# A recommendation tower on one core: one more gathered table, an earlier split look-up, and the second Gram of a block moved to its end

## The chip, the cores and the metric

The kernel runs on one core of one Trainium2 chip. The metric is the device time in microseconds (us) of one execution. Before the change it is 358.69 us, the median of 3 runs (357.91 to 358.98).

## What is computed

A batch of 2048 samples goes through 26 embedding tables of 128 columns, a matrix of pairwise products, and three dense layers. Cut to what matters:

```
e  = stack([tbl_f[ids[:, f]] for f in range(26)])      # 2048 x 26 x 128
sd = einsum('bfd,bd->bf', e, dense)                    # each item with the dense features
ss = einsum('bfd,bgd->bfg', e, e)                      # each item with each other item
z  = concat([dense, sd, upper_triangle(ss), dense])    # 607 columns
h  = relu(z @ W_top1 + b_top1)                         # 512
h  = relu(h @ W_top2 + b_top2)                         # 256
y  = h @ W_top3                                        # 1
```

Everything is fp32. Fifteen of the tables have 1000 or 1250 rows, ten 12500 and one 125000 (with the drawn sizes).

## The kernel before

**Tiling.** The 2048 samples are 16 tiles of 128 (T = 2 tiles make a block, so S = 8 blocks of 256 samples). In what follows the first tile of a block is called a and the second b.

**Two ways to fetch a row.** Ten tables of 1000 rows ("LOOKED") lie whole in SBUF, and a row is picked by TensorE: DVE compares the ids of a pair of tables with the row numbers (`compare_ids`, eight instructions for the eight chunks of 128 rows), which makes a one-hot matrix, and TensorE multiplies the table's chunk by it (`look_up`). To run at the fast fp32r rate without loss the table is kept in two parts, `table_hi` (ACT rounds it, `table_high`) and `table_lo` (what is left, DVE, `table_low`). So a pair costs 2 tables x 8 chunks x 2 parts = 32 matmuls of 256 columns. Before these parts exist, the first block looks up in the raw fp32 table (`look_up_raw_pair`), which the profile also shows as 32 matmul records per pair. The other 16 tables, and in some blocks the tenth of the ten, are gathered by indirect DMAs that POOL issues one after another (`rows`, four "quads" of four tables per tile; `last_rows` for the tenth table), and TensorE turns the gathered rows over with transposes (`turn(s, i, k)`: block, tile of the block, quad). A block in which the tenth table is gathered is called a block of nine looked-up tables; before, these are blocks 1, 3, 5 and 7.

**Per tile after that.** ACT copies all looked-up and turned items into `eT`; `gram` makes the 27 x 27 products of each sample (256 matmul records of 27 columns per tile); DVE transposes and packs the triangle (`features`); TensorE turns it over (`turn_feats`), ACT copies it (`feats_out`, into `featsT`), then `layer1` (4 x 4 matmuls), ACT's ReLU (`h1_out`), `layer2`, and DVE's `last_layer`.

**What sets the order.** There is no scheduler. Each engine's order is the order of its code, and semaphores tie them. TensorE's order in a block is `any_block(s)`, one body that is run 8 times by a loop on the chip (`pe.Fori`, with `pe.If(s > 0)` around what the first block leaves out): pairs 0 to 3 with the last tile's features and quads 0 to 2 of tile a between them, the last pair, quad 3, layer 1 of the block before's tile b, Gram a, quads 0 and 1 of b, layer 2 of the block before's b, quad 2 of b, features a, quad 3 of b, layer 1 of a, Gram b, layer 2 of a, and back to the top of the loop. The first block's pairs 0 to 3 stand ahead of the loop, in raw form. In the first block ACT and DVE also make the two parts of the tables, in PSUM places that Gram, layers and look-ups use later (`LOW_ORDER`, `LOW_AT`), so Gram and features wait for that.

POOL runs freely ahead: it waits for a quad's turn two tiles back before it overwrites the quad.

Of the kernel before, what the change touches and what calls it, by code (L numbers as in the profile page):

```python
# [44 lines left out]
def dlrm_tower_kernel(nc, dense_columns, ids, id_columns, tables, W_top1, b_top1, W_top2, b_top2, W_top3, y):  # L45
# [28 lines left out]
    RAW_PAIRS = 4  # L74
# [4 lines left out]
    LOW_ORDER = (8, 9, 0, 1, 2, 3, 4, 5, 6, 7)  # L79
    LOW_AT = (0, 1, 0, 1, 0, 1, 2, 1, 2, 1)  # L80
# [31 lines left out]
    with ctx:  # L112
# [62 lines left out]
        row_of_ok = sem("row_of_ok")  # L175
        w1s_ok = sem("w1s_ok")
# [6 lines left out]
        extra_in = sem("extra_in")  # L183
        turned = sem("turned")
# [99 lines left out]
        def _(pool):  # L284
# [6 lines left out]
            def gather_extra(s):  # L291

                if s > 1:

                    pool.wait_ge(looked_up, PAIRS * (s - 2) + PAIRS)
# [25 lines left out]

        @block.tensor
        def _(pe):
# [20 lines left out]
            def look_up_pair(s, q):  # L344
# [6 lines left out]
                pe.wait_ge(lo_ok, NM)  # L351
# [3 lines left out]
            def look_up(q, h):  # L355
                j = 2 * q + h
                for c in range(VC):
                    pe.matmul(lk[q % 2][:, h, :], table_hi[:, j, c, :], onehot[q % HOT][:, c, BS * h:BS * h + BS],  # L358
# [6 lines left out]
            def last_pair(s):  # L365

                q = PAIRS - 1
                pe.wait_ge(looked_copied, PAIRS * s + q)
                of_block = len(range(q % HOT, PAIRS, HOT))
                pe.wait_ge(onehot_ok[q % HOT], VC * of_block * s + VC * (q // HOT + 1))  # L370
# [10 lines left out]
                with pe.If(s % 2 < 1):  # L381
# [32 lines left out]
            def layer1(t, i):  # L414

                pe.wait_ge(h2_taken, t + 1)
                for m in range(M1):
# [20 lines left out]
            def any_block(s):  # L438

                with pe.If(s > 0):  # L440
                    for q in range(RAW_PAIRS):
# [14 lines left out]
                turn(s, 1, 2)  # L456
# [3 lines left out]
                turn(s, 1, 3)  # L460
# [20 lines left out]
            layer1(N - 1, 1)  # L481
# [3 lines left out]
        def _(act):  # L485
# [53 lines left out]
            table_high(4)  # L539
            table_high(5)  # L540
            looked_out(0, 1)
            items_out(0, 0)
            for j in range(6, NM):
                table_high(j)
            looked_out(0, 2)
            items_out(0, 1)
            for n in range(4):
                high_for_low(n)
# [3 lines left out]
            high_for_low(5)  # L552
            dense_out(0)
            dense_out(1)
            looked_out(0, 4)
            items_out(0, 3)

# [8 lines left out]
            items_out(1, 3)  # L566
            h1_out(0, "h1a", (0, 1))
            h1_out(0, "h1b", (2, 3))
            for s in range(1, S):
# [12 lines left out]
                items_out(b, 1)  # L582
                items_out(b, 2)
                feats_out(a)
                items_out(b, 3)
                dense_out(b)
                h1_out(a, "h1a", (0, 1))
                h1_out(a, "h1b", (2, 3))
            feats_out(N - 1)
# [4 lines left out]
        def _(dve):  # L594
# [70 lines left out]
            dve.wait_ge(w1s_in, 16)  # L665
            dve.wait_ge(w1d_in, 16)
            dve.tensor_tensor(w1s, w1s, w1d, ALU.add).then_inc(w1s_ok, 1)
            for n in range(5, NM):
# [5 lines left out]
            for s in range(1, S):  # L674
                a, last_b = T * s, T * s - 1
                features(last_b)
                last_layer(a - T)
# [9 lines left out]
                if s + 1 < S:  # L687
                    compare_ids(s + 1, 1)
            features(N - 1)
            last_layer(N - 2)  # L690
# [39 lines left out]
```

## Time and profile before

| what | value |
|---|---|
| median of 3 runs | 358.69 us |
| the profiled execution | 358.95 us, of which the span from first to last instruction is 357.2 us |
| PE (TensorE matmul) busy | 341.4 us, 96% of the span |
| DVE busy | 267.3 us, 75% |
| POOL busy | 251.8 us, 71%, without its gaps of 0.3 us between gathers |
| ACT busy | 113.4 us, 32% |
| mean granted TensorE clock | 0.995 |

The span is what the profile can explain; 1.75 us lie around it. "Busy" of PE is modelled, since matmuls are pipelined: one 256-column matmul is shown with 0.28 us, but they start 0.12 us apart. How long TensorE's work takes is therefore read from starts, and from the chain of waits, not from durations. PEld is the weight load of the same matmul, PEldq the sequencer that hands both out (register, branch and semaphore instructions; not counted as busy). In the profile "issue" means that the engine had nothing handed to it.

### The profile page before, as it was taken

The numbers are of one execution on the slowest core, as the hardware profiler recorded it, in microseconds if no ns is written. First come the engines' busy times: TensorE is split into PE (matmuls) and PEld (weight loads), VectorE is DVE, ScalarE is ACT, GpSimd is POOL, SyncE is SP. The second block draws the span as 40 slices with busy tenths as digits, with TensorE's granted clock in tenths as the row PEclk, the third lists the DMA queues.
The fourth block names the chain that finished last, engine by engine and source line by source line (L and its number), as shares of the span: only waits on it lengthen the run. The fifth ranks groups of instructions, "written<-read, shape, count | busy, mean of one in ns | idle before, by whom it ended". The sixth has DMA issues, their size and how long they took to land.

```text
span 357.2 us, 14298 instructions
## 1 busy us (share of the span) xinstructions
PE 341.4 (96%) x6296; PEld 319.4 (89%) x6296; DVE 267.3 (75%) x508; ACT 113.4 (32%) x221; POOL 251.8 (71%) x271
## 2 busy tenths in 40 slices
PE   7999877999999999999999999999999999999996
PEld 6788866999889988999889989899889998899985
DVE  2999698999958958599666968399767987483321
ACT  2466751123402233124312224033222324023321
POOL 5777777777777777777777777777777777777300
PEclk9999989999999999999999999999999999999999
DMA  5999224245332342324331442323332432312100
GB/s 206 375 369 258 85 57 97 73 117 122 82 88 76 87 118 62 84 82 111 89 89 51 112 118 57 88 81 99 101 92 56 110 94 77 88 51 54 41 1 4
DMA packets 20399, 36.66 MB, mean 103 GB/s; under 512 B 6205, under 2 KB 9149, under 8 KB 20380
## 3 DMA queue, kind: packets, MB, share of 16 engines
q0 software_dynamic: 8448, 17.32, 18.6%
q1 hardware_dynamic: 11932, 19.12, 18.2%
q8 instruction: 8, 0.13, 0.2%
q14 instruction: 11, 0.09, 0.1%
HBM read 36.41 MB, written 0.01 MB: 102 GB/s over the span
## 4 chain that ended last, share of the span: by engine, by line
PE 91%; issue 3%; ACT 3%; DMA 2%; DVE 1%; SPq 0%; DVEq 0%
PE lk L358 18%; PE lk L360 18%; PE gm L401 14%; PE mx L424 13%; PE lk L339 8%; PE mx L434 8%; PE tp L389 7%; PE mx L419 4%; DMA table_raw<-in_tbl_dram 2%; ACT eT L516 2%; PE mx L411 1%; ACT featsT L523 1%; DVE gram_i L624 0%; PE lk L379 0%; ACT eT L505 0%
## 5 line engine op out<-in xcount | busy, mean ns | idle before, releaser
L317 POOL DMA_INDIRECT rows<-in_tbl_dram,ids_sb x256 | 243.5, 951 | 79.5 <-issue 76.5
L619 DVE TENSOR_SCALAR onehot<-idb,row_of 128x513 fp32r<-128x513 int32 x296 | 195.1, 739 | 21.4 <-PE lk L360 15.2
L358 PE MATMUL lk<-onehot,table_hi 128*128 128x256 f32 x544 | 134.1, 288 | 0.0
L360 PE MATMUL lk<-onehot,table_lo 128*128 128x256 f32 x544 | 130.3, 281 | 0.0
L358 PEld LDWEIGHTS lk<-onehot,table_hi 128*128 128x128 f32 x544 | 102.6, 189 | 0.3
L360 PEld LDWEIGHTS lk<-onehot,table_lo 128*128 128x128 f32 x544 | 102.5, 188 | 0.2
L505 ACT ACTIVATE eT<-lk 128x512 f32<-128x512 f32 x40 | 26.8, 671 | 140.2 <-PE lk L360 129.7
L401 PE MATMUL gm<-eT 128*27 128x27 f32 x4096 | 52.7, 194 | 9.6 <-issue 3.5
L401 PEld LDWEIGHTS gm<-eT 128*27 128x27 f32 x4096 | 43.7, 104 | 18.9 <-issue 16.6
L624 DVE STREAM_TRANSPOSE gram_i<-gm 128x864 f32<-128x864 f32 x16 | 17.3, 1083 | 54.0 <-PE gm L401 54.0
L424 PE MATMUL mx<-featsT,weights 117*128 117x128 f32 x384 | 54.4, 278 | 0.9 <-ACT featsT L523 0.2
L516 ACT ACTIVATE eT<-tp 128x512 f32<-128x512 f32 x64 | 39.0, 624 | 37.0 <-PE tp L389 37.0
L424 PEld LDWEIGHTS mx<-featsT,weights 117*128 117x128 f32 x384 | 48.3, 193 | 2.5 <-ACT featsT L523 2.5
L389 PE MATMUL tp<-ident,rows 128*128 128x128 f32 x256 | 38.2, 278 | 0.3 <-ACT eT L516 0.3
L529 ACT ACTIVATE h1T<-mx,b 128x128 f32<-128x128 f32 x64 | 20.1, 365 | 37.2 <-PE mx L424 37.2
L389 PEld LDWEIGHTS tp<-ident,rows 128*128 128x128 f32 x256 | 30.0, 142 | 1.8 <-ACT eT L516 0.5
L434 PE MATMUL mx<-weights,h1T 128*128 128x256 f32 x128 | 31.2, 386 | 0.0
L339 PE MATMUL lk<-onehot,table_raw 128*128 128x256 f32 x128 | 29.3, 384 | 0.4 <-DMA table_raw<-in_tbl_dram 0.4
L339 PEld LDWEIGHTS lk<-onehot,table_raw 128*128 128x128 f32 x128 | 23.6, 190 | 5.3 <-DVE onehot L619 1.8
L434 PEld LDWEIGHTS mx<-weights,h1T 128*128 128x128 f32 x128 | 23.0, 190 | 3.0 <-ACT h1T L529 0.3
L419 PE MATMUL mx<-dT,weights 128*128 128x128 f32 x128 | 25.1, 277 | 0.0
L419 PEld LDWEIGHTS mx<-dT,weights 128*128 128x128 f32 x128 | 19.6, 193 | 0.1
(38 smaller groups left out, 140.5 us busy)
## 6 DMA issues: line engine op xcount, KB each, us to landing
idb<-in_id_columns_dram SPq DMA_DIRECT2D x37, 258.0 KB, 6.7
table_raw<-in_tbl_dram SPq DMA_DIRECT2D x10, 512.0 KB, 12.2
rows<-in_tbl_dram,ids_sb POOLq DMA_INDIRECT x256, 2.5
dT<-in_r_dense_features_dram SPq DMA_DIRECT2D x16, 64.0 KB
weights<-in_W_top_dram SPq DMA_DIRECT2D x1, 702.0 KB
weights<-in_id_columns_dram SPq DMA_DIRECT2D x2, 258.0 KB, 12.9
weights<-in_W_top_dram SPq DMA_DIRECT2D x1, 512.0 KB, 7.9
gram_i<-in_id_columns_dram SPq DMA_DIRECT2D x1, 258.0 KB, 10.6
```

The costliest lines, as they stand in the source:

```text
L317: pool.indirect_dma_start(rows[t % T][:, x - NM, :], None, tables[f], bass.IndirectOffsetOnAxis(ids_sb[:, t, f:f + 1], 0)).then_inc(rows_i ...
L339: last_mm = pe.matmul(lk[q % 2][:, h, :], table_raw[:, j, c, :], onehot[q % HOT][:, c, BS * h:BS * h + BS].bitcast(fp32), start=(c == 0), ...
L358: pe.matmul(lk[q % 2][:, h, :], table_hi[:, j, c, :], onehot[q % HOT][:, c, BS * h:BS * h + BS], start=(c == 0), stop=False)
L360: last_mm = pe.matmul(lk[q % 2][:, h, :], table_lo[:, j, c, :], onehot[q % HOT][:, c, BS * h:BS * h + BS], start=False, stop=(c == VC - 1))
L389: last_mm = pe.transpose(tp[(FILLS * i + k) % 2][:, j, :], rows[i][:, x - NM, :], ident[:, :])
L401: last_mm = pe.matmul(gm[SLOT * c:SLOT * c + ITEMS, at, 0:ITEMS], items, items, start=True, stop=True)
L419: pe.matmul(out[:, m % 2, :], w1s[:, P * m:P * m + P], dT[:, i, :], start=True, stop=False)
L424: last_mm = pe.matmul(out[:, m % 2, :], w1[:, k, P * m:P * m + P], featsT[:, k, :], start=False, stop=(k == ZC - 1))
L434: last_mm = pe.matmul(mx[1][:, 0:M2, :].rearrange("p m b -> p (m b)"), h1T[:, k, :], w2[:, k, :], start=(k == 0), stop=(k == M1 - 1))
L505: act.activation(eT[:, :, 2 * q:2 * q + 2], lk[q % 2][:, :, :].rearrange("p f n -> p n f"), ACT.Copy).then_inc(looked_copied, 1)
L516: act.activation(eT[:, P * (t % T):P * (t % T) + P, quad[0]:quad[0] + len(quad)], tp[n % 2][:, 0:len(quad), :].rearrange("p f n -> p n f") ...
L619: dve.tensor_scalar(onehot[q % HOT][:, c, 0:IDP * IDW], ids_of[:, :, 0:IDW], row_of[:, c:c + 1], None, ALU.is_equal).then_inc(onehot_ok[q ...
```

## The change

Four things change.

1. The first block's fourth pair (pair 3) is no longer looked up raw ahead of the loop: it stands in the loop body, outside the `If`, in two parts. For this, tables 6 and 7 are split first (`LOW_ORDER`), ACT makes rounded copies earlier, and DVE splits three tables before it compares the ids of pair 4. The last pair may start when six of its eight compares are made. The sum of two parts of W_top1 (`w1s`) now reads a copy in PSUM that ACT makes.
2. Five blocks of nine tables instead of four: 1, 3, 4, 6 and 7. POOL gathers ten times for the tenth table instead of eight times, and signals on a semaphore of its own (`extra_ready`).
3. In TensorE's order features a go ahead of quad 2 of b; quad 3 of b goes behind layer 1 of a; and Gram b goes behind layer 2 of a, so that it is the last thing in the loop body. ACT's and DVE's orders follow.
4. `layer1` is written in two halves, called one behind the other.

```diff
-    RAW_PAIRS = 4
+    RAW_PAIRS = 3
...
-    LOW_ORDER = (8, 9, 0, 1, 2, 3, 4, 5, 6, 7)
-    LOW_AT = (0, 1, 0, 1, 0, 1, 2, 1, 2, 1)
+    LOW_ORDER = (6, 7, 8, 9, 0, 1, 2, 3, 4, 5)
+    LOW_AT = (0, 1, 0, 1, 1, 1, 2, 1, 2, 1)
+
+    NINE = [s for s in range(S) if s * 5 % 8 > 2]
...
-                    if t // T % 2 == 1 and t % T == 0 and k == FILLS - 1:
+                    if t // T in NINE and t % T == 0 and k == FILLS - 1:
                         gather_extra(t // T)
+                    if t % T == 1 and k == 0:
+
+                        if t // T in NINE:
+                            pool.wait_ge(extra_in, 16 * T * (NINE.index(t // T) + 1))
+                        pool.sem_inc(extra_ready, 1)
...
-                pe.wait_ge(lo_ok, NM)
+                if q < RAW_PAIRS:
+                    pe.wait_ge(lo_ok, NM)
+                else:
+
+                    pe.wait_ge(hi_ok, 2 * q + 2)
+                    pe.wait_ge(lo_ok, 2)
...
+                pe.wait_ge(onehot_ok[q % HOT], made + VC - 2)
                 pe.wait_ge(hi_ok, NM)
-                pe.wait_ge(lo_ok, 2)
-                look_up(q, 0)
-                with pe.If(s % 2 > 0):
-
-                    pe.wait_ge(extra_in, 16 * s + 16)
+                pe.wait_ge(lo_ok, 3)
+                look_up(q, 0, made + VC)
+                with pe.If(s * 5 % 8 > 2):
+                    pe.wait_ge(extra_ready, s + 1)
...
+                look_up_pair(s, 3)
+                turn(s, 0, 2)
                 last_pair(s)
-                turn(s, 0, FILLS - 1)
+                turn(s, 0, 3)
                 with pe.If(s > 0):
-                    layer1(T * s - 1, 1)
+                    layer1(T * s - 1, 1, 0)
+                    layer1(T * s - 1, 1, 1)
                 gram(s, 0)
                 turn(s, 1, 0)
                 turn(s, 1, 1)
                 with pe.If(s > 0):
                     layer2(T * s - 1)
-                turn(s, 1, 2)
 
                 pe.wait_ge(lo_ok, NM)
                 turn_feats(T * s, 0)
-                turn(s, 1, 3)
+                turn(s, 1, 2)
 
                 pe.wait_ge(w1s_ok, 1)
                 pe.wait_ge(w1_in, 16)
-                layer1(T * s, 0)
-                gram(s, 1)
+                layer1(T * s, 0, 0)
+                layer1(T * s, 0, 1)
+                turn(s, 1, 3)
                 pe.wait_ge(w2_in, 16)
                 layer2(T * s)
+                gram(s, 1)
...
-            for q in range(PAIRS):
+            for q in range(4):
                 compare_ids(0, q)
-            for n in range(5):
+            for n in range(3):
                 table_low(n)
-
-            dve.wait_ge(lo_ok, 5)
+            compare_ids(0, 4)
+            table_low(3)
+            dve.wait_ge(w1s_in, 16)
+            dve.wait_ge(w1d_out, 1)
+            dve.tensor_tensor(w1s, w1s, hi_for_low[0][:, 0:N1], ALU.add).then_inc(w1s_ok, 1)
...
             for s in range(1, S):
                 a, last_b = T * s, T * s - 1
+                last_layer(a - T)
                 features(last_b)
-                last_layer(a - T)
```

TensorE's order at the end of the loop body, before (`L434` is layer 2, `L401` Gram b, `L478` the loop's own end; the names are out<-in):

```order
L424 MATMUL mx<-featsT,weights 128x128 x3
L395 REGISTER_ALU
L396 REGISTER_ALU
L401 MATMUL gm<-eT 27x27 x128
L430 REGISTER_ALU
L434 MATMUL mx<-weights,h1T 128x256 x2
L433 REGISTER_ALU
L434 MATMUL mx<-weights,h1T 128x256 x2
L478 REGISTER_ALU
L478 COMPARE_AND_BRANCH
```

And of the change (`L407` is quad 3 of b, `L453` layer 2, `L419` Gram b, `L501` the loop's end):

```order
L443 MATMUL mx<-featsT,weights 128x128 x3
L404 REGISTER_ALU
L407 MATMUL tp1<-ident,rows1 128x128 x4
L449 REGISTER_ALU
L453 MATMUL mx<-weights,h1T 128x256 x2
L452 REGISTER_ALU
L453 MATMUL mx<-weights,h1T 128x256 x2
L413 REGISTER_ALU
L414 REGISTER_ALU
L419 MATMUL gm<-eT 27x27 x128
L501 REGISTER_ALU
L501 COMPARE_AND_BRANCH
```

The long run of short matmuls now touches the branch, and layer 2 stands ahead of it.

DVE's order in the first block, before (`L619` compares the ids of one pair, `L602` makes one table's low part, `L667` sums the two parts of W_top1):

```order
L619 TENSOR_SCALAR onehot0<-weights,row_of 128x513 x8
L619 TENSOR_SCALAR onehot1<-weights,row_of 128x513 x8
L602 TENSOR_TENSOR table_lo<-table_raw,gm 128x1024
L602 TENSOR_TENSOR table_lo<-table_raw,mx 128x1024
L602 TENSOR_TENSOR table_lo<-table_raw,gm 128x1024
L602 TENSOR_TENSOR table_lo<-table_raw,mx 128x1024
L602 TENSOR_TENSOR table_lo<-table_raw,gm 128x1024
L664 MEMSET gm 128x1024
L667 TENSOR_TENSOR weights<-weights,h1T 128x512
```

And of the change (`L650` compares, `L633` makes a low part, `L697` sums):

```order
L650 TENSOR_SCALAR onehot0<-weights,row_of 128x513 x8
L633 TENSOR_TENSOR table_lo<-table_raw,gm 128x1024
L633 TENSOR_TENSOR table_lo<-table_raw,mx 128x1024
L633 TENSOR_TENSOR table_lo<-table_raw,gm 128x1024
L650 TENSOR_SCALAR onehot1<-weights,row_of 128x513 x8
L633 TENSOR_TENSOR table_lo<-table_raw,mx 128x1024
L697 TENSOR_TENSOR weights<-weights,gm 128x512
L700 MEMSET gm 128x1024
L633 TENSOR_TENSOR table_lo<-table_raw,mx 128x1024 x2
```

Three low parts moved ahead of the compares of pair 4; the other work keeps its order.

## Rows read from the trace of the kernel before

**Rows 1.** The page: the chain's shares, the instruction queue, the gathers.

```profile
PE 91%; issue 3%; ACT 3%; DMA 2%; DVE 1%; SPq 0%; DVEq 0%
...
q8 instruction: 8, 0.13, 0.2%
...
rows<-in_tbl_dram,ids_sb POOLq DMA_INDIRECT x256, 2.5
```

**Rows 2.** Busy time by stretch: block 1 (nine tables) and block 2 (ten).

```profile
63.96:104.29 40.33, 39.49 (x778) 37.40 (x778) 36.29 (x66) 11.46 (x25) 30.58 (x33) 1.00 0.41 98
104.29:145.91 41.62, 40.85 (x793) 38.91 (x792) 32.22 (x65) 11.55 (x25) 31.40 (x34) 1.00 0.32 87
```

**Rows 3.** Chain of waits, end of block 1: start, length, what.

```profile
92.03 1.73 PE mx L434 x8
...
94.23 0.64 ACT eT L516
...
95.28 0.94 PE mx L424 x6
...
102.37 1.92 PE mx L434 x8
...
104.41 0.12 PE lk L360
```

**Rows 4.** TensorE's sequencer at that loop edge: first and last start.

```profile
L478 PEldq ALU_OP  x1: 32/32/32, 102.3 to 102.3; - x1
...
L351 PEldq EVENT_SEMAPHORE  x1: 51/51/51, 103.2 to 103.2; - x1
```

**Rows 5.** Behind Gram a of block 1: sequencer, then the next weight loads.

```profile
L386 PEldq ALU_OP  x1: 32/32/32, 90.8 to 90.8; - x1
...
L389 PEld LDWEIGHTS tp<-ident,rows x7: 139/140/145, 90.9 to 91.5; 128*128 128x128 f32 x7
```

**Rows 6.** Four Grams by stretch: length, PE and PEld busy, clock, DMA.

```profile
98.90:102.37 3.47, 3.15 (x256) 2.64 (x256) 1.00 0.54 113
332.68:335.59 2.91, 2.73 (x256) 2.41 (x256) 1.00 0.33 89
343.49:345.79 2.30, 2.27 (x256) 2.16 (x256) 1.00 0.00 0
```

**Rows 7.** Timeline: POOL's last gather, and the turn that uses it.

```profile
333.64 0.95 POOL L317 DMA_INDIRECT rows<-in_tbl_dram,ids_sb  x1 [0.30 <-issue]
...
338.94 0.60 PE L389 MATMUL tp<-ident,rows 128*128 128x128 f32 x4
```

**Rows 8.** PE's timeline in block 0: start, length, line, count, idle before.

```profile
30.32 7.07 PE L339 MATMUL lk<-onehot,table_raw 128*128 128x256 f32 x32
...
43.02 3.22 PE L401 MATMUL gm<-eT 128*27 128x27 f32 x227 [0.98 <-ACT eT L516]
...
60.49 1.53 PE L401 MATMUL gm<-eT 128*27 128x27 f32 x96 [1.96 <-issue]
```

**Rows 9.** Features a, quad 3, layer 1 of block 0 by stretch: PE's clock.

```profile
50.50:56.34 5.84, 5.84 (x47) 5.72 (x50) 5.84 (x10) 2.17 (x5) 4.32 (x6) 0.78 0.19 48
```

**Rows 10.** DVE's timeline in block 0.

```profile
21.97 10.56 DVE L619 TENSOR_SCALAR onehot<-weights,row_of 128x513 fp32r<-128x513 int32 x16
...
47.18 1.22 DVE L602 TENSOR_TENSOR table_lo<-table_raw,mx 128x1024 fp32r<-128x1024 f32 x1
48.32 1.08 DVE L624 STREAM_TRANSPOSE gram_i<-gm 128x864 f32<-128x864 f32 x1
```

**Rows 11.** ACT's timeline in block 0: a rounded copy of a table.

```profile
43.72 1.03 ACT L498 ACTIVATE mx<-table_raw 128x1024 fp32r<-128x1024 f32 x1
```

**Rows 12.** Timeline behind the last Gram.

```profile
345.81 1.08 DVE L624 STREAM_TRANSPOSE gram_i<-gm 128x864 f32<-128x864 f32 x1 [6.54 <-PE gm L401]
...
347.76 0.59 PE L411 MATMUL mx<-ident,feats 128*117 128x128 f32 x3
```

**Rows 13.** PE's timeline: the tenth table's rows turned over in block 1.

```profile
82.66 0.38 PE L379 MATMUL lk<-ident,last_rows 128*128 128x128 f32 x2
```

More of the change, by code:

```diff
@@ L72, in dlrm_tower_kernel @@
     PAIRS = NM // 2
-    RAW_PAIRS = 4
+    RAW_PAIRS = 3
     HOT = 3
-    LOW_ORDER = (8, 9, 0, 1, 2, 3, 4, 5, 6, 7)
-    LOW_AT = (0, 1, 0, 1, 0, 1, 2, 1, 2, 1)
+    LOW_ORDER = (6, 7, 8, 9, 0, 1, 2, 3, 4, 5)
+    LOW_AT = (0, 1, 0, 1, 1, 1, 2, 1, 2, 1)
+    NINE = [s for s in range(S) if s * 5 % 8 > 2]
+    assert S == 8 and NINE == [1, 3, 4, 6, 7]
     order = slot_order(F)
@@ L350, in look_up_pair, with look_up @@
                 pe.wait_ge(onehot_ok[q % HOT], VC * of_block * s + VC * (q // HOT + 1))
-                pe.wait_ge(lo_ok, NM)
+                if q < RAW_PAIRS:
[3 more added lines that the diff above has]
+                    pe.wait_ge(lo_ok, 2)
                 look_up(q, 0)
                 look_up(q, 1).then_inc(looked_up, 1)
-            def look_up(q, h):
+            def look_up(q, h, made=None):
                 j = 2 * q + h
                 for c in range(VC):
+                    if made is not None and c == VC - 2:
+                        pe.wait_ge(onehot_ok[q % HOT], made)
                     pe.matmul(lk[q % 2][:, h, :], table_hi[:, j, c, :], onehot[q % HOT][:, c, BS * h:BS * h + BS],
@@ L367, in last_pair @@
                 q = PAIRS - 1
+                made = VC * len(range(q % HOT, PAIRS, HOT)) * s + VC * (q // HOT)
                 pe.wait_ge(looked_copied, PAIRS * s + q)
-                of_block = len(range(q % HOT, PAIRS, HOT))
-                pe.wait_ge(onehot_ok[q % HOT], VC * of_block * s + VC * (q // HOT + 1))
+                pe.wait_ge(onehot_ok[q % HOT], made + VC - 2)
                 pe.wait_ge(hi_ok, NM)
-                pe.wait_ge(lo_ok, 2)
-                look_up(q, 0)
-                with pe.If(s % 2 > 0):
-                    pe.wait_ge(extra_in, 16 * s + 16)
+                pe.wait_ge(lo_ok, 3)
+                look_up(q, 0, made + VC)
+                with pe.If(s * 5 % 8 > 2):
+                    pe.wait_ge(extra_ready, s + 1)
                     for i in range(T):
@@ L380, in last_pair @@
                     last_mm.then_inc(looked_up, 1)
-                with pe.If(s % 2 < 1):
+                with pe.If(s * 5 % 8 < 3):
+                    pe.wait_ge(lo_ok, 4)
                     look_up(q, 1).then_inc(looked_up, 1)
@@ L412, in turn_feats, with layer1 @@
                 last_mm.then_inc(mx_filled, 1)
-            def layer1(t, i):
-                pe.wait_ge(h2_taken, t + 1)
-                for m in range(M1):
+            def layer1(t, i, half):
+                if half == 0:
+                    pe.wait_ge(h2_taken, t + 1)
+                for m in (2 * half, 2 * half + 1):
                     out = mx[1 - m // 2]
@@ L480, in _ @@
             turn_feats(N - 1, 1)
-            layer1(N - 1, 1)
+            layer1(N - 1, 1, 0)
+            layer1(N - 1, 1, 1)
             layer2(N - 1)
@@ L538, in _ @@
             looked_out(0, 0)
-            table_high(4)
-            table_high(5)
+            for j in range(4, 7):
+                table_high(j)
+            high_for_low(0)
+            table_high(7)
+            high_for_low(1)
             looked_out(0, 1)
             items_out(0, 0)
-            for j in range(6, NM):
-                table_high(j)
+            table_high(8)
+            high_for_low(2)
+            table_high(9)
             looked_out(0, 2)
             items_out(0, 1)
-            for n in range(4):
-                high_for_low(n)
+            high_for_low(3)
+            act.wait_ge(w1d_in, 16)
+            act.wait_ge(lo_ok, 3)
+            act.activation(hi_for_low[0][:, 0:N1], w1d, ACT.Copy).then_inc(w1d_out, 1)
+            dense_out(0)
+            dense_out(1)
             looked_out(0, 3)
@@ L657, in _ @@
             dve.wait_ge(row_of_ok, 1)
-            for q in range(PAIRS):
+            for q in range(4):
                 compare_ids(0, q)
-            for n in range(5):
+            for n in range(3):
                 table_low(n)
-            dve.wait_ge(lo_ok, 5)
+            compare_ids(0, 4)
[3 more added lines that the diff above has]
+            dve.tensor_tensor(w1s, w1s, hi_for_low[0][:, 0:N1], ALU.add).then_inc(w1s_ok, 1)
+            dve.wait_ge(w1s_ok, 1)
             dve.memset(gm[:, :, :].rearrange("p i f -> p (i f)"), 0.0).then_inc(gram_turned, 1)
[L665 to L668, printed above, removed]
+            for n in range(4, NM):
                 table_low(n)
@@ L688, in _ @@
                     compare_ids(s + 1, 1)
+            last_layer(N - 2)
             features(N - 1)
-            last_layer(N - 2)
             last_layer(N - 1)
```

16 lines of the change are left out of this document (8 added, 8 removed).

## The prediction, made before the change was run

> **What bounds the kernel now.** I began with the page: PE makes up 91% of the chain of waits and is busy 96% of the span [rows 1]. So time comes only from TensorE's own stream: fewer matmuls, or fewer holes between them. Next I read busy time by block: a block of nine tables takes 40.33 us, one of ten 41.62 [rows 2]. Then the chain at a block's end and the sequencer's rows there, to see what a different order uncovers [rows 3 to 5]. Last came the two engines that could step in: POOL, which gathers every 1.25 us without a break [rows 7], and DVE and ACT in block 0 [rows 9 to 11]. The profiled execution took 358.95 us, 1.75 more than its span; the sum below is made against it, and it lies 0.26 above the median of 358.69.
>
> A matmul of 256 columns counts 0.12 us here [rows 3], a quad of transposes 0.45, layer 2 1.73 [rows 3]; layer 1 is four groups of two plus six records, 0.9 us each, 3.6 in all (the stretch from 95.28 to the Gram at 98.90 [rows 3, 6]).
>
> **Block 0.** Before, the raw pair 3 takes PE 7.07 us [rows 8]; 32 matmuls in two parts take 3.8. Of these 3.2 us not all arrive, as the parts must exist. DVE's eight compares take 5.3 us (10.56 for 16), a low part 1.2, a rounded copy on ACT 1.03 [rows 10, 11]. Compares of pair 3 end at 27.3 (half way through the row at 21.97). Low parts of tables 6 and 7 follow to 29.7, and PE, whose raw pair 2 ends at about 30.0, waits for nothing: pair 3 runs 30.5 to 34.3. DVE goes on with table 8 to 30.9, compares pair 4 to 36.2 and splits table 9 to 37.4. The last pair starts at 34.8, when six compares are made, but its second half needs table 9 and ends at 39.3. Before it ended at 41.6 (pair 3's end at 37.4, a quad, 32 matmuls). Gram a starts 1.4 us behind it as before, at 40.7 instead of 43.02 [rows 8]: 2.3 us are left of 3.2.
>
> They shrink again behind Gram a. Features a need all ten low parts, since ACT's copies stand in the same PSUM. Before, the last part ended at 48.4 and the transpose began at 48.32 [rows 10]. Now six parts are left after 38.9 (w1s and a memset, 1.6 us, follow table 9). They alternate with ACT's copies, mostly in one place: I get the last at 47.3, features done at 49.3, turn_feats at 49.35 instead of 50.5. So only 1.15 us are left.
>
> From there to layer 1's end PE took 5.84 us at a granted clock of 0.78 of full, that is, partly at 1.2 GHz, after long holes [rows 9]. At full clock the same work would be 4.5. In the new order PE idles from 47 to 49.4, so I don't expect the drop to vanish; I take a bit more than half of it, layer 1 ending at 54.5. Then quad 3 (0.45), layer 2 (1.73), Gram b, 5.7 us as before, 1.96 of it a stall without instructions [rows 8], and the loop edge (0.95, next part). First look-up of block 1: 63.3 instead of 63.6. Block 0 is worth **-0.3**. Its bounds: -2.9, if the clock holds and the stall goes; +0.9, if both stay and DVE comes half a us later.
>
> **The loop edge.** Now layer 2, 1.73 us of matmuls already handed out, lies between Gram b and the branch. The sequencer's work for the branch, the `If` and the first wait runs from 102.3 to 103.25, all under it, and look-ups follow layer 2 at once [rows 3, 4]. In the new order Gram b stands there. How far does the sequencer run ahead in a Gram? Behind Gram a its next instruction is at 90.8 and the next weight load at 90.9 [rows 5]: hardly at all, since these matmuls take 9 ns each (2.30 us for 256 [rows 6]). So the 0.95 us lie bare at each edge. Against this the small hole around layer 2 goes: there it takes 1.92 us to the first look-up, elsewhere 1.73 [rows 3], so 0.19. That is +0.76 an edge. The edge into block 1 is counted above; six more make **+4.6**. Bounds: 0.1 an edge, if a queue of handed-out Gram matmuls covers it, and 0.95, if nothing goes; 0.6 to 5.7.
>
> The Trainium skill (Runtime: NRT & Kernel Launch, Instruction fetch mechanics) says that only two 16 KiB lines of instructions are held, and that a taken branch to a target outside them forces a fetch before execution goes on. This trace disagrees: the instruction queue brought 8 packets in the whole run [rows 1], fewer than one pass and a refetch at each of 7 edges would need. By the rule there would be such a fetch at each edge; that is the fourth rival, worked out there.
>
> **The wait before layer 1.** At 94.23 ACT copies quad 2 first, then featsT, and layer 1 starts at 95.28, 0.37 late with its restart [rows 3]. With features a ahead of quad 2, ACT is free at once; turn_feats' result leaves at +0.5, the copy ends at +1.0, and PE has a quad and two matmuls to do until +0.99. About 0.1 is left, so -0.25 in each of blocks 1 to 7: **-1.75** (bounds -2.6 and -0.7). Quad 3 and layer 2 behind layer 1 wait for nothing new: the second ReLU pair ends 0.7 after layer 1, layer 2 needs it at 0.87.
>
> **One more block of nine.** 16 matmuls (1.9 us) go, two transposes (0.2) come [rows 13]: 1.66. The two kinds of block differ by 1.29 [rows 2]. I take **-1.4**. The price is two gathers, 2.5 us of POOL.
>
> **POOL.** Its last gather starts at 333.64 and lands 2.5 later, at 336.1; PE turns these rows at 338.94 [rows 1, 7]. Now it starts at 336.14 and lands at 338.6. But quad 3 stands 3.6 us later in PE's order, behind layer 1, so it is due at about 343 in my forecast: no wait. If PE gained much, POOL would stop it: from 338.6 on, quad, layer 2, Gram, features and the 9.4 us behind 347.76 end the span at 354.5. That is a floor of **356.3 us** for this kernel, whatever PE does.
>
> Grams are slow while POOL gathers: 3.47 us with DMA running, 2.91 where POOL stops half way, 2.30 after it [rows 6]. POOL now ends at 337.1, so Gram a of block 7 (332.68 before) runs wholly beside it: **+0.6** (0 to 0.8). Gram b of block 7 stays behind it.
>
> **The end.** Before, DVE's features of the last tile (345.81 to 347.7) ran under layer 2, and PE went on at 347.76 [rows 12]. Now layer 2 is done before Gram b, and nothing is left to run beside these features. Layer 2's time comes on top: **+1.75** (1.6 to 1.9).
>
> DVE in the other blocks: `last_layer` now runs during Gram b, features begin at its end and last 2.0 us; PE asks for them after the edge and 32 look-ups, 4.7 us. Covered. Block 1's last compares end 0.8 earlier than before, and so PE is not late there.
>
> **Sum.** -0.3 + 4.6 - 1.75 - 1.4 + 0.6 + 1.75 = +3.5 us: 362.45 against 358.95, and against the median 362.2.
>
> **Rivals.**
> - Block 0 gives its best (-2.9 in place of -0.3): +0.9, 359.6. For it: the 2.3 us are really there at Gram a, and the fetch stall depends on where a block of instructions ends. Against: DVE's chain of low parts.
> - Faster: the edge is covered. If enough Gram matmuls are handed out ahead, the edge costs 0.1 instead of 0.76, in block 0 too, and the sum is 3.5 - 7 x 0.66 = -1.1; with 0.7 more from block 0's clock -1.8, 356.9, just above POOL's floor. The place is the loop edge, and it decides from a lead of some 0.6 us in the sequencer. Against: the lead in rows 5 is 0.1. The Trainium skill (Advanced Engine Details and Errata, Engine Queue Depths) gives TensorE a queue of 64; if it were full at Gram's end, that would be half a us of cover. Rows 5 speak against it.
> - The change doesn't do what it says: if table 9's wait or POOL's signal holds PE in block 0, Gram a stays at 43.02 and block 0 loses about 1 instead of gaining: 363.5.
> - Each edge refetches its instructions. [Rows 8] show what missing instructions cost: 1.96 us, 1.0 more than the 0.95 already counted. Seven edges: 369.
>
> **Numbers.** A measurement of this kernel tells 0.3% (1.1 us) from no change. Chances: my forecast 0.63, block 0's best 0.13, edge covered 0.12, change blocked 0.06, refetch 0.06. Faster by over 0.3% 0.12 (the covered edge), within 0.3% 0.13 (block 0's best), slower 0.75. The range, 358.7 to 364.6, leaves out most of the covered edge, and the refetch.
>
> **What would show it.** Right: a PE gap of 0.8 to 0.9 us between the last Gram record and the first look-up at each of 7 edges, named issue; no wait before layer 1 over 0.2; Gram a of block 0 at about 40.7 and turn_feats at about 49.4; block 4 some 1.4 shorter than block 2; about 2.0 us between the last Gram and turn_feats. Wrong: look-ups within 0.2 us of Gram b, PE waiting for POOL's rows, or block 1 starting before 61.5.

## The result, and the profile after

The changed kernel takes 365.12 us (median of 4 runs, 364.46 to 365.4) against 358.68 us (4 runs): a ratio of 1.0174, 95% interval 1.0154 to 1.0194. It is slower by 6.4 us, where 3.5 were forecast, and outside the range. The profiled execution took 364.96 us, of which 363.2 are its span: 6.0 more than before, and this is what the rows below have to explain. The forecast range ended at 364.6.

The page of the changed kernel, its header, the instruction queue, the chain's shares, the look-ups and the Grams (columns of the last two: busy us, mean ns | idle before, releaser):

```profile
span 363.2 us, 14289 instructions
PE 340.4 (94%) x6282; PEld 317.2 (87%) x6282; DVE 267.5 (74%) x508; ACT 114.4 (32%) x222; POOL 252.7 (70%) x273
...
q8 instruction: 7, 0.11, 0.1%
...
PE 83%; DVE 9%; issue 5%; DMA 1%; ACT 0%; SPq 0%; DVEq 0%
...
L376 PE MATMUL lk<-onehot,table_hi 128*128 128x256 f32 x552 | 136.9, 288 | 4.9 <-issue 4.6
...
L419 PE MATMUL gm<-eT 128*27 128x27 f32 x4096 | 53.6, 194 | 8.8 <-issue 2.8
```

TensorE is shown busy for 1 us less than before (340.4 against 341.4) and sits idle longer. The look-ups now have 4.6 us of "issue" in front of them; before, their line had nothing:

```profile
L358 PE MATMUL lk<-onehot,table_hi 128*128 128x256 f32 x544 | 134.1, 288 | 0.0
```

Busy time by stretch, with the granted clock in the column before the DMA share, for block 1, block 2, block 4, and the first 3.4 us of block 1:

```profile
63.42:106.09 42.67, 41.19 (x777) 38.86 (x777) 37.00 (x71) 11.52 (x25) 32.31 (x34) 0.96 0.39 94
106.09:148.71 42.62, 41.22 (x790) 38.96 (x791) 31.79 (x63) 11.58 (x25) 32.32 (x34) 1.00 0.32 87
189.68:230.96 41.28, 39.62 (x777) 37.20 (x777) 31.99 (x63) 11.60 (x25) 31.23 (x34) 1.00 0.35 88
...
63.42:66.80 3.38, 3.38 (x16) 3.38 (x17) 3.35 (x11) 0.00 (x0) 2.65 (x3) 0.50 0.21 58
```

A block of ten tables went from 41.62 to 42.62 [rows 2]. The same block 1 went from 40.33 to 42.67, and its clock says why it is worse than the others: for its first 3.4 us TensorE was granted 0.50, 1.2 GHz, and started 16 look-up matmuls, where block 4 starts 28 in the same time at 2.4 GHz: they start 0.21 us apart instead of 0.12.

**The loop edge.** The chain of waits at the end of block 1, which answers to [rows 3] (start, length, what), and the waits grouped (total us, times, longest):

```profile
100.80 0.86 PE mx L453 x4
101.66 0.70 PE gm L419 x53
...
105.11 0.31 PE gm L419 x7
105.41 0.68 issue
106.09 0.35 PE lk L376
106.44 0.12 PE lk L378
```

```profile
PEld lk L376 <- issue: 5.2, 7, 0.8
PE lk L376 <- issue: 4.6, 7, 0.7
PEld mx L429 <- issue: 2.5, 7, 0.7
```

Seven times, once an edge, TensorE has nothing handed to it for 0.7 us; from the start of the last Gram record to the first look-up it is 0.82 to 0.86 us at every edge. Seven packets came on the instruction queue in the whole run, one fewer than before. The last of them lies at the first edge, from 63.3 to 64.3 us, and that edge's gap is as long as the others; none comes at the six edges behind it.

**Features a.** TensorE's timeline around layer 2 and the turn of features a (`L429`), and DVE's first instruction for them (`L655`), in block 2 and in block 4 (start, length, line, count, idle before):

```profile
130.85 3.98 PE L419 MATMUL gm<-eT 128*27 128x27 f32 x256
...
135.22 1.08 DVE L655 STREAM_TRANSPOSE gram_i<-gm 128x864 f32<-128x864 f32 x1 [3.94 <-PE gm L419]
...
135.69 1.89 PE L453 MATMUL mx<-weights,h1T 128*128 128x256 f32 x8
137.42 0.55 PE L429 MATMUL mx<-ident,feats 128*117 128x128 f32 x3
...
212.79 3.78 PE L419 MATMUL gm<-eT 128*27 128x27 f32 x254
...
216.58 0.94 POOL L327 DMA_INDIRECT rows<-in_tbl_dram,ids_sb  x1 [0.30 <-issue]
217.25 1.08 DVE L655 STREAM_TRANSPOSE gram_i<-gm 128x864 f32<-128x864 f32 x1 [2.39 <-PE gm L419]
...
217.43 1.89 PE L453 MATMUL mx<-weights,h1T 128*128 128x256 f32 x8
...
219.60 0.58 PE L429 MATMUL mx<-ident,feats 128*117 128x128 f32 x3 [0.28 <-DVE feats L672]
```

In block 2 the transpose starts 0.39 us after the Gram's last record ends, and layer 2 takes 1.73 us to the turn of the features. In block 4 it starts 0.68 after it, the features are late, and 2.17 us pass from layer 2 to the turn. Block 6 has the same, with 2.10. A quad of transposes stood in this place before, 0.44 us long, and hid it.

**The end.** The last Gram and what follows it, which answers to [rows 7, 12]:

```profile
337.72 2.34 PE L419 MATMUL gm<-eT 128*27 128x27 f32 x256
...
349.43 2.34 PE L419 MATMUL gm<-eT 128*27 128x27 f32 x256
351.82 1.08 DVE L655 STREAM_TRANSPOSE gram_i<-gm 128x864 f32<-128x864 f32 x1 [1.39 <-PE gm L419]
353.77 0.59 PE L429 MATMUL mx<-ident,feats 128*117 128x128 f32 x3 [2.00 <-DVE feats L672]
```

The features of the last tile lie bare for 2.0 us. Gram a of block 7 takes 2.3 us, not the 3.5 that the forecast came to: POOL's last gather ended at 336.2, before the Gram began.

### The profile page after: what moved, and what is told of

The parts are those of the page before. It is cut to its first block, busy times and chain, and to the rows that moved or that the text cites. A ratio compares the mean times of both kernels' runs of the same rounds, so it can differ in the third digit from the quotient of the medians.

```text
span 363.2 us, 14289 instructions
## 1 busy us (share of the span) xinstructions
PE 340.4 (94%) x6282; PEld 317.2 (87%) x6282; DVE 267.5 (74%) x508; ACT 114.4 (32%) x222; POOL 252.7 (70%) x273
## 4 chain that ended last, share of the span: by engine, by line
PE 83%; DVE 9%; issue 5%; DMA 1%; ACT 0%; SPq 0%; DVEq 0%
PE lk L376 18%; PE lk L378 17%; PE gm L419 15%; PE mx L443 12%; PE tp L407 8%; PE mx L453 7%; DVE onehot L650 7%; PE mx L438 4%; PE mx L429 2%; DMA idb<-in_id_columns_dram 1%; DVE table_lo L633 1%; DVE gram_i L655 1%; PE lk L396 0%; ACT eT L529 0%; ACT eT L540 0%
## 5 line engine op out<-in xcount | busy, mean ns | idle before, releaser
L650 DVE TENSOR_SCALAR onehot<-idb,row_of 128x513 fp32r<-128x513 int32 x296 | 195.1, 738 | 21.1 <-PE lk L378 15.0
L376 PE MATMUL lk<-onehot,table_hi 128*128 128x256 f32 x552 | 136.9, 288 | 4.9 <-issue 4.6
L378 PE MATMUL lk<-onehot,table_lo 128*128 128x256 f32 x552 | 133.6, 282 | 0.0
L376 PEld LDWEIGHTS lk<-onehot,table_hi 128*128 128x128 f32 x552 | 105.2, 191 | 5.9 <-issue 5.2
L378 PEld LDWEIGHTS lk<-onehot,table_lo 128*128 128x128 f32 x552 | 105.1, 190 | 0.0
L419 PEld LDWEIGHTS gm<-eT 128*27 128x27 f32 x4096 | 44.4, 104 | 20.0 <-issue 17.6
L419 PE MATMUL gm<-eT 128*27 128x27 f32 x4096 | 53.6, 194 | 8.8 <-issue 2.8
L655 DVE STREAM_TRANSPOSE gram_i<-gm 128x864 f32<-128x864 f32 x16 | 17.3, 1082 | 50.1 <-PE gm L419 50.1
L407 PE MATMUL tp<-ident,rows 128*128 128x128 f32 x256 | 38.6, 279 | 1.5 <-issue 1.5
L407 PEld LDWEIGHTS tp<-ident,rows 128*128 128x128 f32 x256 | 30.2, 143 | 2.3 <-issue 1.7
L453 PE MATMUL mx<-weights,h1T 128*128 128x256 f32 x128 | 30.4, 380 | 0.0
L453 PEld LDWEIGHTS mx<-weights,h1T 128*128 128x128 f32 x128 | 23.0, 190 | 2.7 <-ACT h1T L553 0.3
L349 PE MATMUL lk<-onehot,table_raw 128*128 128x256 f32 x96 | 22.2, 385 | 0.2 <-issue 0.2
L349 PEld LDWEIGHTS lk<-onehot,table_raw 128*128 128x128 f32 x96 | 17.6, 190 | 4.4 <-DVE onehot L650 1.8
L680 DVE TENSOR_TENSOR h<-mx,b 128x256 f32<-128x256 f32 x16 | 6.8, 424 | 19.8 <-PE mx L453 19.7
```

Of the source, the lines that this page charges most:

```text
L349: last_mm = pe.matmul(lk[q % 2][:, h, :], table_raw[:, j, c, :], onehot[q % HOT][:, c, BS * h:BS * h + BS].bitcast(fp32), start=(c == 0), ...
L378: last_mm = pe.matmul(lk[q % 2][:, h, :], table_lo[:, j, c, :], onehot[q % HOT][:, c, BS * h:BS * h + BS], start=False, stop=(c == VC - 1))
L407: last_mm = pe.transpose(tp[(FILLS * i + k) % 2][:, j, :], rows[i][:, x - NM, :], ident[:, :])
L419: last_mm = pe.matmul(gm[SLOT * c:SLOT * c + ITEMS, at, 0:ITEMS], items, items, start=True, stop=True)
L453: last_mm = pe.matmul(mx[1][:, 0:M2, :].rearrange("p m b -> p (m b)"), h1T[:, k, :], w2[:, k, :], start=(k == 0), stop=(k == M1 - 1))
L650: dve.tensor_scalar(onehot[q % HOT][:, c, 0:IDP * IDW], ids_of[:, :, 0:IDW], row_of[:, c:c + 1], None, ALU.is_equal).then_inc(onehot_ok[q ...
```

## The experiments

All kernels of one batch ran on one chip beside the kernel before, whose medians there were 358.96 (first four), 358.74 (e5 to e8) and 358.80 (e9 to e11). The ratios go against these.

**e1, the new order alone.** The kernel before, with the change's third part (features a ahead of quad 2 of b, quad 3 behind layer 1, Gram b behind layer 2, and ACT's and DVE's orders):

```diff
-                turn(s, 1, 2)
...
                 turn_feats(T * s, 0)
-                turn(s, 1, 3)
+                turn(s, 1, 2)
...
                 layer1(T * s, 0)
-                gram(s, 1)
+                turn(s, 1, 3)
...
                 layer2(T * s)
+                gram(s, 1)
```

> The kernel before with the new order alone (features a ahead of quad 2, quad 3 of b behind layer 1, Gram b last in the loop body). If bare loop edges and a bare last features carry the loss: seven edges at 0.7 us, 1.75 at the end, less 0.1 a block for the shorter wait before layer 1, together +5.5 us or so, 364 to 365 us, with a gap of 0.6 to 0.7 us named issue ahead of each block's first look-up. If instead the loss comes with the other parts (a longer stretch at 1.2 GHz in block 0, POOL's two gathers), this kernel takes under 361 us.

Measured: 368.51 us (366.37 to 370.55, 4 runs), ratio 1.0266, 1.0212 to 1.0320. The order alone is worse than the whole change. The prediction's own terms for it come to +5.4; its profiled execution took 368.88 us, 9.9 more than before's. In its profile two stretches, at the first edge and among the last layers, ran at half clock:

```profile
64.30:67.70 3.40, 3.26 (x15) 3.29 (x16) 3.37 (x11) 0.00 (x0) 2.49 (x4) 0.50 0.21 55
357.80:361.20 3.40, 3.40 (x19) 3.40 (x18) 0.00 (x0) 0.62 (x2) 0.00 (x0) 0.50 0.02 5
```

In either stretch TensorE is busy nearly throughout. The first pair of block 1 takes 5.31 us, where the other blocks' take 3.88, and the last layer 1 takes 1.6 us more than in the change (5.7 against 4.1): some 3 us in all for the two stretches. Features a are late as well, by 0.4 us in block 3 and 0.2 in block 1. So the direction was the order's work, and the lowered clock, which is not in my sum, makes it dearer.

**e2, Gram b back ahead of layer 2.** The changed kernel, with quad 3 between layer 1's halves (ACT's and DVE's orders follow):

```diff
                 layer1(T * s, 0, 0)
+                turn(s, 1, 3)
                 layer1(T * s, 0, 1)
-                turn(s, 1, 3)
+                gram(s, 1)
...
                 layer2(T * s)
-                gram(s, 1)
```

> The changed kernel with Gram b ahead of layer 2 of a again (quad 3 of b between the halves of layer 1); the rest of the change stays. If the edges and the end carry the loss: 365.1 less 7 x 0.7 less 1.75 = 358.4, or 357 if the stretch at 1.2 GHz at the first edge goes too; each edge without a gap before the look-ups. If the clock and the longer Grams carry it by themselves: still over 361 us.

Measured: 359.48 us (357.9 to 360.84, 7 runs), ratio 1.0008, 0.9983 to 1.0033: no difference from before. By the two ratios (1.0174 and 1.0008) some 6 of the 6.4 us hang on this one place. The rest of the change does not pay in spite of a fifth block of nine; block 2 of this kernel shows why:

```profile
102.55:145.04 42.49, 41.42 (x792) 39.11 (x791) 31.87 (x64) 11.59 (x25) 32.13 (x35) 1.00 0.35 87
```

That is 0.87 us more than before [rows 2], with no bare edge. Features a are late here too: layer 2 of b takes 2.16 us to their turn instead of 1.73, and the Gram behind is 0.3 longer.

**e3, the first block's part alone.** The changed kernel with before's order and four blocks of nine:

```diff
-    NINE = [s for s in range(S) if s * 5 % 8 > 2]
+    NINE = [s for s in range(S) if s % 2 > 0]
...
+                turn(s, 1, 2)
...
                 turn_feats(T * s, 0)
-                turn(s, 1, 2)
+                turn(s, 1, 3)
...
                 layer1(T * s, 0, 0)
                 layer1(T * s, 0, 1)
-                turn(s, 1, 3)
+                gram(s, 1)
...
                 layer2(T * s)
-                gram(s, 1)
```

> The kernel before with the first block's part alone (pair 3 in two parts, new order of low parts). By the forecast's steps block 1 starts some 1.2 to 1.9 us earlier than before (the 0.95 edge is not there), 357 to 357.5 us. If the longer hole before features a costs it all in clock: no change, 358.7, with 6.8 us at a granted clock of half instead of 3.4.

Measured: 358.18 us (10 runs), ratio 0.9984, 0.9970 to 0.9998. In the profile block 1 begins at 61.12 instead of 63.60, 2.5 us earlier; this profiled execution took 357.13 us, 1.8 less than before's, and the median is 0.8 lower. So the part is worth some 0.2% by itself, only just clear of no difference. In the change block 1 began at 63.42, 2.3 us later than here: the bare edge accounts for 0.7 of that. The change also ran 6.8 us of block 0 at half clock, where this kernel ran 3.4 (43.8 to 47.2), but what that cost is not shown by itself.

**e4, five blocks of nine alone.**

```diff
-                    if t // T % 2 == 1 and t % T == 0 and k == FILLS - 1:
+                    if t // T in NINE and t % T == 0 and k == FILLS - 1:
...
-                with pe.If(s % 2 > 0):
+                with pe.If(s * 5 % 8 > 2):
```

> The kernel before with five blocks of nine tables alone. If one look-up is worth 1.4 us and POOL's lag takes none of it: 357.3. If POOL's last rows, now landing at 338.6 with quad 3 of the last tile due at 338.94 - 1.4 = 337.5, stop PE: about 1 us of it is lost, 358.3, and the page shows PE's transposes waiting for the rows' DMA.

Measured: 358.87 us (10 runs), ratio 1.0011, 0.9993 to 1.0028: nothing. TensorE's timeline at the last quad tells where the gain went:

```profile
339.00 0.63 PE L396 MATMUL tp<-ident,rows 128*128 128x128 f32 x4 [1.52 <-DMA rows<-in_tbl_dram,ids_sb]
```

With TensorE ahead of the change's pace, POOL's last rows come 1.5 us too late. The 1.66 us of matmuls are saved in block 4 and paid back there. That is the POOL floor of the prediction: in the change quad 3 stands later in TensorE's order, and TensorE was late enough to hide it. Gram a of block 7 also takes 0.67 us longer here than before, beside POOL: that is the prediction's +0.6, in a kernel where its condition held.

**e5, the edge filled.** The changed kernel with eight transposes, whose result nothing reads, between Gram b and the branch:

```diff
                 layer2(T * s)
                 gram(s, 1)
+                for j in range(2 * QUAD):
+                    pe.transpose(tp[1][:, j % QUAD, :], ident[:, :], ident[:, :])
```

> The changed kernel with eight transposes of the identity into tp1, which nothing reads, behind Gram b of each block: 0.9 us more of TensorE work in each of 8 blocks. If the edge is bare because nothing handed out covers the sequencer: the gap of 0.84 us fills, the seven edges cost nothing or up to 0.1 more, and only the last block pays if its features end later: 365.1 within 0.5 us. If the 0.84 us are a cost that comes on top of any work (a fetch, a drained pipeline): 365.1 + 8 x 0.9 = 372.

Measured: 363.98 us (363.69 to 365.32, 4 runs), ratio 1.0152, 1.0125 to 1.0180. Eight times 1.0 us of work was added, and the kernel is not slower than the change. That it is faster, by 1.1 us in the medians, is not shown: the two intervals overlap. The chain of waits at the end of block 1:

```profile
103.80 0.29 PE gm L419 x6
104.09 1.02 PE tp L492 x8
105.12 0.12 PE lk L376
```

The 0.68 us of issue are gone, and 1.02 us of transposes stand in their place. From the start of the last Gram record to the first look-up it is 0.97 us at four edges, 0.1 more than bare, and 1.2 at the edges behind blocks 3 and 5, where the weight loads are left 0.2 us idle. At the first edge, where the transposes ran at half clock, it is 1.8. A cost on top of any work would have made 1.8 or 1.9 of each. This shows by itself that the edge costs what the branch takes, and that long matmuls in front of the branch hide nearly all of it.

**e6, TensorE kept busy in the first block.** Quad 1 of b is turned five more times where TensorE waits for features a:

```diff
                 turn(s, 1, 0)
+                with pe.If(s < 1):
...
+                    for _ in range(5):
+                        for j, x in enumerate(QUADS[1]):
+                            pe.transpose(tp[(FILLS + 1) % 2][:, j, :], rows[1][:, x - NM, :], ident[:, :])
                 turn(s, 1, 1)
```

> The changed kernel with 20 transposes more in block 0 (quad 1 of b turned five times more, the same result), where TensorE waits for features a: 2.2 us of work in a hole of 1.55 or more. If the idle time there brings the stretches at the lower clock: the 6.8 us at half clock shorten, and the 3.4 us at half clock at the first loop edge (1.5 us) go: 363 to 364. If they come from the thin Gram stretches and not from this hole: the same stretches, and 0 to 0.7 us more.

Measured: 365.32 us (363.77 to 368.3, 6 runs), ratio 1.0153, 1.0127 to 1.0179, as the change. The profiled execution was the slowest of the six (368.3 us). Most of the transposes, with the hole that is left in front of them, and two stretches:

```profile
48.18 4.10 PE L480 MATMUL tp<-ident,rows 128*128 128x128 f32 x18 [0.64 <-issue]
...
45.90:52.70 6.80, 6.16 (x43) 5.71 (x31) 6.77 (x16) 0.62 (x1) 5.17 (x6) 0.50 0.21 54
66.40:69.80 3.40, 3.40 (x18) 3.40 (x18) 3.37 (x12) 0.00 (x0) 2.49 (x4) 0.50 0.23 60
```

The hole is 0.64 us instead of 1.55, and both stretches are still there. So this hole is not needed for the one at the first edge. The one in block 0 this run can't test, as it begins at 45.9, before the transposes; but in the change too it begins at 46.3, ahead of the hole, which starts at 47.43. That the hole makes the stretches more frequent is not excluded: two of the six runs had a mean clock of 0.995 and took 363.77 and 364.48 us, where the change's four had 0.977 to 0.986. What brings the stretches on is open.

**e7, ACT's copy alone.** e3, with ACT copying the turned features a ahead of quad 2 from block 1 on, and TensorE's order as before:

```diff
+                feats_out(a)
                 items_out(b, 2)
-                feats_out(a)
                 items_out(b, 3)
```

> The kernel of e3_first_block_only with one thing more: ACT copies features a ahead of quad 2 of b. TensorE keeps the order of before, so turn_feats comes late enough for the features, and Gram b stays ahead of layer 2. If ACT's order alone makes the wait before layer 1: 0.3 us a block off e3 until POOL binds; POOL's last rows land at 336.1, and e3 turns them at about 336.4, so at most 0.9 us in all: 357.3. If the wait is the latency of features, turn and copy: no change against e3.

Measured: 357.16 us (355.24 to 358.22, 8 runs), ratio 0.9947, 0.9925 to 0.9968: faster than both kernels. From the end of layer 2 of b to the end of the first group of layer 1 (`L442`) it takes 2.28 or 2.29 us in every block, where before it takes 2.46 or 2.47 [rows 3]. The chain of waits in block 1:

```profile
90.73 1.73 PE mx L452 x8
...
93.90 0.85 PE mx L442 x6
```

**e8, POOL shifted.** The changed kernel with POOL started later by one `memset` of 400 columns, so that its gathers fall elsewhere against the Grams:

```diff
+                if t == 2:
+                    pool.memset(pool_pad[:, :], 0.0)
```

> The changed kernel with one memset of 400 columns on POOL ahead of tile 2's gathers: POOL's 1.25 us beat is shifted by some 0.5 us and nothing else. In the changed kernel DVE starts features 0.22 us after a Gram when POOL is idle, 0.54 in most blocks and 0.85 in blocks 4 and 6, and only there TensorE waits before features a (0.4 us each). If the beat of the gathers decides this: the 0.85 and the wait move to other blocks, and Gram lengths change by 0.1 to 0.3 each, the whole by less than 1 us. If it is set by the block (nine tables): blocks 4 and 6 keep both.

Measured: 365.56 us (363.77 to 366.26, 4 runs), ratio 1.0190, 1.0165 to 1.0216: no different from the change. In its profile (363.77 us, the fastest of the four) block 0 is 1.7 us shorter, and Gram a of block 7 is 0.8 and what follows the last turn of features 1.3 longer. Block 4 shows the late features gone (the expectation counts DVE's start from the start of the Gram's last record, some 0.2 us before its end):

```profile
214.41 1.08 DVE L658 STREAM_TRANSPOSE gram_i<-gm 128x864 f32<-128x864 f32 x1 [2.04 <-PE gm L422]
...
214.91 1.89 PE L456 MATMUL mx<-weights,h1T 128*128 128x256 f32 x8
216.63 0.51 PE L432 MATMUL mx<-ident,feats 128*117 128x128 f32 x3
```

DVE starts 0.50 us ahead of layer 2 instead of 0.18, and layer 2 takes 1.72 to the turn; it is 1.73 in all seven blocks. So the late start comes from where POOL's gather stands against the Gram's end, and it is worth 0.8 us here. The edit touches POOL alone. The other profiles bear it out: of the 182 Grams in blocks 1 to 7 of all 13, DVE starts 0.64 to 0.70 us after 60, and at 59 of these a gather had begun within 0.1 us of the Gram's end.

**e9, Gram b alone.** The kernel before with Gram b behind layer 2 (and DVE's last layer ahead of its features), all else as before:

```diff
                 layer1(T * s, 0)
-                gram(s, 1)
...
                 layer2(T * s)
+                gram(s, 1)
```

> The kernel before with Gram b alone moved behind layer 2 of the first tile (and DVE's last layer ahead of its features); quads, features a, nines and the first block as before. If each edge costs 0.8 us once the Gram touches it and the last tile's features lose their cover at the end, seven edges give 5.6 and the end 1.75: 366.1, and 367.6 with a stretch at 1.2 GHz at the first edge as in the change. If instead the surplus of the order comes mostly from features a ahead of quad 2 and quad 3 behind layer 1, this kernel is near 361.

Measured: 366.95 us (365.73 to 368.31, 4 runs), ratio 1.0221, 1.0191 to 1.0252. The run whose mean clock was 1.000 took 365.73, where before took 358.2 to 359.0 at that clock. That is 6.7 to 7.5 more, and seven edges of 0.8 with 1.75 at the end make 7.35. The other three, at 0.986 to 0.991, took 366.6 to 368.3. In the profile the lowered clock covers the first edge:

```profile
62.20:69.00 6.80, 6.18 (x51) 6.08 (x39) 6.19 (x15) 0.00 (x0) 4.97 (x7) 0.50 0.30 77
```

As far as one run at full clock can, this splits the loss of 8.2 us: some 7 are the order's holes, and the rest is the clock.

**e10, ACT's swap on the kernel before**, and **e11, e7 once more**:

```diff
-                items_out(b, 2)
                 feats_out(a)
+                items_out(b, 2)
                 items_out(b, 3)
```

> The kernel before with one edit: from block 1 on ACT copies the turned features a ahead of quad 2 of b. If ACT's order is what delays layer 1, the hole before it shrinks by 0.19 us in each of seven blocks, 1.3 us in all: 357.4. If PE's turns of quad 3 hide it already, no change: 358.7.

> The first block's part of the change with that swap of ACT's copies once more. If its 0.53% below the kernel before was real, 357.2 again, and 0.5 below the swap alone; if it was chance, 358.2 as the first block's part alone.

Measured: e10 358.45 us (356.42 to 361.12, 12 runs), ratio 0.9979, 0.9957 to 1.0001; its hole is 2.28 as in e7, but that it is faster is not shown. e11 356.55 us (355.13 to 357.64, 6 runs), ratio 0.9927, 0.9901 to 0.9952. The first block's part and the swap together, 0.5 to 0.7% below the kernel before on two chips, are the best version found; e11 lies 0.5% below e10 on the same chip, with the intervals apart, so the first block's part counts in it.

## Why the prediction was wrong, step by step

The direction and the main reason held; the size did not. The measured 365.12 us lie above the range, and the step that failed is named below: features a, the length of the Grams and the clock stood in the sum at nothing. The 6.0 us between the two profiled executions, by the prediction's terms (blocks 1 to 6 summed over the starts and ends of the same groups of matmuls in both traces):

| term | forecast | measured |
|---|---|---|
| block 0 to the first look-up of block 1 | -0.3 | -0.2 |
| six loop edges | +4.6 | +4.2 |
| wait before layer 1, blocks 1 to 7 | -1.75 | -0.9 |
| one more block of nine | -1.4 | -1.65 |
| Gram a of block 7 | +0.6 | -0.65 |
| the end | +1.75 | +1.75 |
| features a late in blocks 4 and 6 | none | +0.8 |
| Grams of blocks 1 to 6 | none | +1.4 |
| first pair of block 1, at half clock | none | +1.4 |
| block 1's other look-ups | none | -0.2 |
| sum | +3.5 | +6.0 |

- **The loop edge: right.** 0.82 to 0.86 us bare at each of seven edges, named issue, against 0.8 to 0.9 forecast; e5 and e9 show it by itself. What is saved around it is 0.1 us in layer 2 and 0.1 in the pair behind, so an edge is worth 0.7 in all, against 0.76. The lead of the sequencer in a Gram is what [rows 5] gave, 0.1 us: of the 0.95 us of its work about 0.1 is hidden. The Trainium skill (Advanced Engine Details and Errata, Engine Queue Depths) gives TensorE a queue of 64; at 9 ns a matmul [rows 6] an estimate from it is over half a us of cover. The edges show 0.1, so the trace does not agree that the queue was full there.
- **The refetch: it fell.** Seven packets came in the run, none of them at the last six edges, and the edges are equal. The Trainium skill (Runtime: NRT & Kernel Launch, Instruction fetch mechanics) gives TensorE 128 KiB of instruction memory, beside the two lines of 16 KiB that the prediction took from it. Seven packets of 16 KiB are 112 KiB, so this trace agrees with the larger figure.
- **The wait before layer 1: mis-sized.** I took 0.25 a block; it is 0.12 or 0.13. ACT's copy still ends 0.16 us after TensorE is ready (the first group of layer 1 takes 0.83 in the chain instead of 0.67), and I had left 0.1; the turn of the features is also 0.05 longer where it follows layer 2. e7 got 0.19 out of ACT's order alone, more than the change got with TensorE's order too.
- **Features a: the step that was missing.** I moved quad 2 behind the features and did not ask what it had covered. It was 0.44 us of slack in front of the turn. DVE starts its transpose 0.05, 0.39 or 0.68 us after the Gram's last record ends in the rows above, and with the latest start features come 0.4 us too late. e8 moved POOL alone and took it away in block 4 and block 6; e1 has it in blocks 1 and 3, e2 in blocks 1, 2 and 5.
- **The Grams: not in the sum.** Gram a of blocks 1 to 6 is 0.6 longer in all, Gram b 0.75. Beside POOL one takes 3.5 to 4.1 us, after it 2.27. The lengths change from block to block and from kernel to kernel, and why is not shown; a term for them belonged in the range.
- **The clock: seen and left out.** I had the half clock in block 0 [rows 9], but only there. In the changed kernel it comes again at the first edge, where TensorE is the bound, and takes 1.4 us: the first pair lasts 5.38 us instead of 3.99. A stretch of it lies at that edge, and begins from 1.9 us before the first look-up to 0.6 behind it, in the profile of all six kernels that end the block with Gram b (the change, e1, e5, e6, e8, e9), and in one of the other seven (e7). In e7 it ends at the edge, and the first pair keeps its 3.99 us. Since e5 has it with the edge filled (and from 61.2 us on, before the edge), it does not take a bare edge to bring it, nor, by e6, the whole hole before features a. What lowers the clock is open.
- **Gram a of block 7: wrong sign.** I put POOL's end at 337.1 and the Gram right beside it. The Gram starts at 337.72, since all the rest was later, and runs at the pace it has without POOL: 2.27 instead of 2.91 [rows 6]. In e4, where it ran beside POOL, it did take 0.67 more.
- **POOL, the end, the nine: right.** No wait for POOL's rows; turn_feats 2.0 us after the last Gram's end, and +1.75 for the end; 16 matmuls fewer in block 4 are worth 1.65, where I took 1.4.
- **Block 0: the number right, in part by luck.** Gram a began at 40.56 (40.7 forecast) and turn_feats at 49.58 (49.4). But layer 1 ended at 55.9, 1.4 us later than the forecast 54.5: its first half, and what stood ahead of it, ran at half clock, which lasted from 46.3 to 53.1. And Gram b took 4.8 us instead of 5.7, as only 0.84 of the stall without instructions fell into it. The other stalls cost less: 1.93 us in Gram a, which ended at 46.1 while DVE's last low part ended at 47.1, and 1.55 up to 48.98, while DVE's features ended at 48.9. The two misses nearly cancel.

No one of them explains the gap of 2.5 us. It is made of 0.85 of the layer 1 term, 0.8 of features a, 1.4 of the Grams and 1.4 of clock, less 1.25 for block 7's Gram, 0.4 for the edges and 0.3 of smaller terms. That features a, Grams and clock add up to 3.6 us and were taken as nothing is what put the forecast outside its range.

## What to carry to other kernels

Put long matmuls, not a run of short ones, in front of a loop's branch on the chip: the sequencer's work for the branch is hidden only by what it has already handed out, and in a run of 9 ns matmuls that is almost nothing. When an instruction is moved away from in front of a wait, count the slack that it gave the wait, in the worst block rather than in the one whose rows were read. And try the cheap half of a reordering first: letting ACT copy in another order took 0.19 us a block off the wait before layer 1, where moving TensorE's own work as well took 0.13.

## What the runs showed of the hardware

- DVE's start on a Gram's result follows the phase of POOL's gathers (e8, and 182 Grams in blocks 1 to 7 of the 13 profiles). With POOL done it comes 0.05 or 0.06 us after the Gram's last record (24 Grams). Where a gather has just begun, within 0.1 us of the Gram's end, it comes 0.64 to 0.70 us after it. Where a gather is 0.84 to 1.05 us old it comes at 0.05 to 0.12 (10 Grams), and otherwise at 0.35 to 0.43 (88).
- The half clock comes in stretches that move from kernel to kernel, and from run to run of one kernel: e10's twelve runs had mean clocks of 0.985 to 1.000. The mean alone does not tell the time: those at 1.000 took 356.42 and 358.49 us, the one at 0.985 took 358.55, and one at 0.986 took 361.12. At the first edge, where TensorE is the bound, a stretch of 3.4 us cost 1.4 to 1.5 us (the change, e1, e6), and in the last layers of e1 1.6.
- A branch of the loop with the `If` and wait behind it costs TensorE 0.82 to 0.86 us when bare, the same at each of the edges into blocks 1 to 7, and with no instruction packet at the last six of them.
